# Three stage boundaries reordered, and the score tile of three recursion levels copied by ScalarE instead of VectorE

**Profiler page.** One profiled execution on the slowest core, in us unless ns is written; L12 is line 12 of the kernel. 1 busy time (PEld: TensorE's weight loads), 2 busy tenths in 40 slices (PEclk: granted clock), 3 DMA queues, 4 the chain that ended last, 5 costly groups with the idle time before them and its releaser, 6 DMA issues. The chain is left out here.

```text
span 1606.9 us, 22240 instructions
## 1 busy us (share of the span) xinstructions
PE 1357.5 (84%) x6951; PEld 850.1 (53%) x6952; DVE 735.5 (46%) x1712; ACT 483.4 (30%) x1027; POOL 485.9 (30%) x635
## 2 busy tenths in 40 slices
PE   5489999999589999899999991978887874889992
PEld 2245555554446545566666660555555563446661
DVE  5657777774542111022222224585858574522224
ACT  2337776776220111112221220303130302013332
POOL 2213333333006000022222211343333321445673
PEclk8759999999989999999999995999999977999996
DMA  3022222220092000101111106200000003302335
GB/s 105 7 74 55 53 56 66 53 55 4 15 399 89 1 0 13 55 30 36 37 35 39 33 27 200 109 0 1 1 0 1 1 1 101 74 17 78 95 96 180
DMA packets 48268, 92.10 MB, mean 57 GB/s; under 512 B 12700, under 2 KB 25180, under 8 KB 46044
## 3 DMA queue, kind: packets, MB, share of 16 engines
q1 hardware_dynamic: 37884, 68.50, 13.6%
q0 software_dynamic: 10304, 22.59, 4.7%
HBM read 69.09 MB, written 21.97 MB: 57 GB/s over the span
## 5 line engine op out<-in xcount | busy, mean ns | idle before, releaser
L523 DVE TENSOR_REDUCE attn_neg<-attn_bank_s 128x1 f32<-128x384 f32 (+3 forms) x352 | 206.0, 637 | 89.8 <-PE attn_bank_s L596 81.5
L551 ACT ACTIVATE attn_PT<-attn_bank_e 128x512 f32<-128x512 f32 (+1 forms) x352 | 181.2, 565 | 94.4 <-PE attn_bank_e L610 82.1
L1358 PE MATMUL m0r_gu<-m0w_up,m0r_xgT 128*128 x468 | 176.4, 527 | 0.0
L594 PE MATMUL attn_bank_s<-attn_KT,attn_QT 72*128 72x384 bf16 (+3 forms) x512 | 144.4, 317 | 5.6 <-DMA attn_KT<-attn_q 5.6
L1079 PE MATMUL m0s_gu<-m0s_XT,m_w_shared_gu 128*128 (+1 forms) x320 | 140.3, 599 | 3.9 <-DMA m_w_shared_d<-m_shared_d 3.9
L752 POOL DMA_INDIRECT m_xg<-m_xn,m_token x86 | 82.7, 962 | 183.4 <-DVE m_token L1009 102.0
L610 PE MATMUL attn_bank_e<-attn_QT,attn_KT 75*128 75x256 bf16 (+3 forms) x512 | 129.5, 307 | 2.2 <-DMA attn_QT<-attn_m 1.6
L1358 PEld LDWEIGHTS m0r_gu<-m0w_up,m0r_xgT 128*128 128x128 f32 x468 | 86.9, 192 | 78.1 <-issue 76.1
L491 POOL TENSOR_SCALAR_AFFINE_SELECT attn_PT<-attn_PT 128x512 f32<-128x512 f32 x128 | 81.2, 634 | 153.4 <-ACT attn_PT L551 153.4
L1314 DVE TENSOR_TENSOR m0r_h<-m0r_silu,m0r_gu 128x640 f32<-128x640 f32 x39 | 32.0, 822 | 179.5 <-ACT m0r_silu L1279 179.5
L596 PE MATMUL attn_bank_s<-maskq,identb 128*128 128x128 bf16 x512 | 104.4, 229 | 0.0
(11 more groups left out here) (305 smaller groups left out, 2357.7 us busy)
## 6 DMA issues: line engine op xcount, KB each, us to landing
m0w_up<-m_up SPq DMA_DIRECT2D x8, 1280.0 KB, 16.9
attn_QT<-attn_q SPq DMA_DIRECT2D x48, 192.0 KB
m1w_up<-m_up SPq DMA_DIRECT2D x4, 1408.0 KB, 15.6
m1r_pair<-m_y SPq DMA_DIRECT2D x16, 256.0 KB, 3.7
attn_q<-attn_SQ SPq DMA_DIRECT2D x16, 240.0 KB, 2.4
m_w_down_early<-m_down SPq DMA_DIRECT2D x4, 768.0 KB, 26.5
m_w_down_early<-m_down SPq DMA_DIRECT2D x4, 704.0 KB
m_w_shared_gu<-m_shared_gu SPq DMA_DIRECT2D x2, 1280.0 KB, 7.6
```

The lines of the kernel that those rows point to most:

```text
L523: dve.tensor_reduce(neg[:, g % 2].rearrange("p (a i) -> p a i", i=ST)[:, a0:a1, i], by_head(bank_s[at % BANKS_S], a1 - a0, (i + 1) * P), A ...
L551: act.activation(PT[:, (ST * g + j) % PTS, a0 * width:a1 * width], bank_e[at % BANKS_E][:, 0:(a1 - a0) * width], ACT.Exp, scale=SCALE).the ...
L594: pe.matmul(bank[:, at0:at0 + width], QT[0:STACK, m % RING, a, half, i * P:(i + 1) * P], KT[0:STACK, m % RING, half, 0:width], start=True, ...
L1358: mm = pe.matmul(gu[:, i, 0:n], xgT[:, u % 2, c * P:(c + 1) * P], W["up"][:, bass.ds(e, 1), c, col:col + n].rearrange("p a n -> p (a n)"), ...
```

**Starting point.**

| | before |
|---|---|
| median of 3 runs | 1607.91 us (1604.89 to 1613.38) |
| the profiled execution's time, its span | 1608.61 us, 1606.9 us |
| PE busy | 1357.5 us (84%) |
| DVE busy | 735.5 us (46%) |
| ACT busy | 483.4 us (30%) |
| POOL busy | 485.9 us (30%) |
| mean granted TensorE clock | 0.924 of full speed |

**Task.**

```python
x = x + causal_attention_with_rope(layernorm(x))     # 32 query heads, 8 key heads, head size 8
x = x + experts0(layernorm(x))                       # 8 routed, top 2, plus shared ones
x = x + rwkv6(layernorm(x))                          # the recurrence below
x = x + experts1(layernorm(x))                       # 16 routed, top 2, plus shared ones

def step(S, inp):                                    # rwkv6, per head of 64 channels, over the tokens
    r_t, k_t, v_t, d_t = inp
    kv = k_t[..., :, None] * v_t[..., None, :]
    y = einsum('bhj,bhji->bhi', r_t, S + u[None, :, :, None] * kv)
    return d_t[..., None] * S + kv, y
```

**Modification.** In the projections `normalise` runs two units ahead of `rotate`, the statistics and roots move with it, ACT moves values out before the first parts, and the second table is loaded after the second sequence's input. In the output projection DVE lays one more half ahead, and the loops are written out. `FirstSums` adds the first sequence tile by tile, with a semaphore for each. POOL no longer clears R and A; ACT does, by copies with scale 0, and only who needs it waits. In levels n = 4, 5 and 6 (h = 16, 32, 64) DVE's masked copy is left out and ACT copies the rectangles, 64 // h for each bank.

```diff
             statistics(0)
             normalise(0)
+            normalise(1)
+            statistics(1)
             for U in range(UNITS2 + 2):
-                if U + 1 < UNITS2:
-                    if (U + 1) % 2 == 0:
-                        normalise(U + 1)
-                    else:
-                        normalise(U + 1)
-                        if U // 2 + 1 < B:
-                            statistics(U // 2 + 1)
+                if U + 2 < UNITS2:
+                    normalise(U + 2)
+                    if U % 2 == 1 and (U + 3) // 2 < B:
+                        statistics((U + 3) // 2)
                 if U < UNITS2:
                     rotate(U)
...
                 if U < UNITS2:
+                    values_out(U)
                     part_out(U, 0)
-                    values_out(U)
...
-            sp.dma_start(sin[:], W["c_sin"]).then_inc(s["tables_loaded"], 16)
             for b in range(1, B):
+                if b == 2:
+                    sp.dma_start(sin[:], W["c_sin"]).then_inc(s["tables_loaded"], 16)
...
-            pairs(dve, lay, add)
+            lay(0, 0)
+            lay(0, 1)
+            for b in range(B):
+                for half in range(2):
+                    if 2 * b + half + 2 < 2 * B:
+                        lay(b + 1, half)
+                    add(b, half)
...
+        for t, T in enumerate(tiles if b == 0 else ()):
+            dve.wait_ge(self.paired_first[t], 16)
+            for k in range(2):
+                if k:
+                    dve.wait_ge(self.summed, 2 * t + 1)
+                dve.scalar_tensor_tensor(X[:, T, :], self.pair[T][:, k * D:(k + 1) * D], self.weight[:, T, k:k + 1],
+                                         X[:, T, :], ALU.mult, ALU.add).then_inc(self.summed, 1)
+            dve.wait_ge(self.summed, 2 * t + 2)
+            dve.bn_stats(self.halves[:, T, :], X[:, T, :]).then_inc(self.halved, 1)
...
-            for i in range(2):
-                pool.memset(Rs[i][:], 0.0).then_inc(s["zeros"], 1)
-            pool.memset(A[:], 0.0).then_inc(s["zeros"], 1)
...
+            def clear_other_head(R):
+                for a, rows in ((1, top), (0, bottom)):
+                    act.activation(R[rows, :, :, a, :].rearrange("p q t n -> p (q t) n"),
+                                   ident[rows, :].unsqueeze(1).to_broadcast([64, DC * ST, P]),
+                                   ACT.Copy, scale=0.0).then_inc(s["cleared"], 1)
...
                         if n:
                             dve.wait_ge(s["rr_made"], UP + m - DC + 1)
-                            read(dve, b, ("a", n - 1, q))
+                            if n <= BY_ACT:
+                                read(dve, b, ("a", n - 1, q))
...
+                        if n >= BY_ACT:
+                            continue
...
-                for _ in range(NL):
+                for n, h in enumerate(LEVELS):
+                    for q in range(DC if n >= BY_ACT else 0):
+                        key = ("a", n, q)
+                        read(act, b, ("a", BY_ACT - 1, q))
+                        filled(act, b, key)
+                        data = bk[key][:].rearrange("p (x n) -> p x n", n=64)
+                        into = A[:, q].rearrange("p t a n -> p (t a) n")
+                        for i in range(64 // h):
+                            rows = slice(2 * h * i, 2 * h * i + h)
+                            act.activation(into[rows, :, 2 * h * i + h:2 * h * (i + 1)], data[rows, :, h * i:h * (i + 1)],
+                                           ACT.Copy).then_inc(s["placed"] if i < 64 // h - 1 else bk.reads(key), 1)
                     yield
```

More of the change, by code:

```diff
@@ L148, in attention @@
         attention_output(nc, X, W, consts, heads, ln["halves"])
[L151 to L161, removed]
 def attention_projections(nc, X, W, consts, ln, heads, values):
@@ L335, in _ @@
             xT_out(0)
+            root_of(1)
             for U in range(UNITS2 + 1):
@@ L338, in _ @@
                     xT_out(U + 1)
-                    if (U + 1) % 2 == 1 and U // 2 + 1 < B:
-                        root_of(U // 2 + 1)
+                if U + 2 < UNITS2 and U % 2 == 1 and (U + 3) // 2 < B:
+                    root_of((U + 3) // 2)
                 if U < UNITS2:
+                    values_out(U)
                     part_out(U, 0)
-                    values_out(U)
                 if U:
@@ L697, in turned_out @@
                     act.activation(aoT[:, t, :], bank_t[t][:, 0:D], ACT.Copy).then_inc(s["aoT_made"], 1)
-            pairs(act, turned_out, lambda b, half: None)
+            for b in range(B):
+                for half in range(2):
+                    turned_out(b, half)
         @block.tensor
@@ L720, in project @@
                     mm.then_inc(s["y_psum"], 1)
-            pairs(pe, turn, project)
+            turn(0, 0)
+            for b in range(B):
+                for half in range(2):
+                    following = 2 * b + half + 1
+                    if following < 2 * B:
+                        turn(following // 2, following % 2)
+                    project(b, half)
 AHEAD = 4
@@ L1116, in __init__ @@
         self.paired = [shop.sem(f"paired_of{b}") for b in range(B)]
+        self.paired_first = [shop.sem(f"paired_first{t}") for t in range(ST)]
         self.summed, self.halved, self.aggr_made, self.veps_made, self.root_made, self.rstd_made = (
@@ L1124, in load @@
             self.pair[ST * b + t] = tile
-            sp.dma_start(tile, pair_of(self.y, ST * b + t)).then_inc(self.paired[b], 16)
+            sp.dma_start(tile, pair_of(self.y, ST * b + t)).then_inc(self.paired[b] if b else self.paired_first[t], 16)
     def combine(self, dve, b):
@@ L1130, in combine @@
         tiles = range(ST * b, ST * (b + 1))
-        dve.wait_ge(self.paired[b], 16 * ST)
-        for k in range(2):
+        if b:
+            dve.wait_ge(self.paired[b], 16 * ST)
+        for t, T in enumerate(tiles if b == 0 else ()):
[7 more added lines that the diff above has]
+            dve.bn_stats(self.halves[:, T, :], X[:, T, :]).then_inc(self.halved, 1)
+        for k in range(2 if b else 0):
             for t, T in enumerate(tiles):
@@ L1137, in combine @@
                                          X[:, T, :], ALU.mult, ALU.add).then_inc(self.summed, 1)
-        for t, T in enumerate(tiles):
+        for t, T in enumerate(tiles if b else ()):
             dve.wait_ge(self.summed, 2 * n + ST + t + 1)
@@ L1440 @@
 LEVELS = [1 << i for i in range(7)]
+BY_ACT = 4
 PAIR = 2
@@ L1552, in rwkv @@
         bk = Banks(shop, front_keys, back_keys)
-        names = ["zeros", "xn_made", "dx_made", "xx_made", "xf_made", "decay_made", "r_made", "rl_made", "rr_made",
+        names = ["zeros", "cleared", "placed", "xn_made", "dx_made", "xx_made", "xf_made", "decay_made", "r_made", "rl_made", "rr_made",
                  "kl_made", "tot_made", "halves_made", "state_made", "yv_made", "stats_made", "norm_made", "z_made"]
@@ L1659, in _ @@
         def _(dve):
-            dve.wait_ge(s["zeros"], UP + 5)
             def front(b):
@@ L1679, in front @@
                     read(dve, b, ("xT", t))
+                if b == 0:
+                    dve.wait_ge(s["zeros"], UP + 2)
                 dve.tensor_tensor(dx[:], xs[:, :, 0:S], xs[:, :, 1:S + 1], ALU.subtract).then_inc(s["dx_made"], 1)
@@ L1728, in back @@
                     dve.wait_ge(W["rwkv_loaded"], 16 * W["rwkv_loads"])
+                    dve.wait_ge(s["cleared"], UP + 5)
                 dve.wait_ge(s["decay_made"], UP + DC * (b + 1))
@@ L1857, in front @@
                                    ACT.Copy).then_inc(bk.reads(key), 1)
+                if b == 0:
+                    clear_other_head(Rs[0])
                 yield
                 yield
+                if b == 0:
+                    act.wait_ge(s["zeros"], UP + 2)
                 move(("lo",), lo[:], S, ACT.Tanh)
                 move(("hi",), hi[0:D_MIX], S, ACT.Tanh, rows=slice(0, D_MIX))
+                if b == 0:
+                    clear_other_head(Rs[1])
+                    columns = [P, DC * ST * PAIR, P]
+                    act.activation(A[:].rearrange("p q t a n -> p (q t a) n"), ident[:].unsqueeze(1).to_broadcast(columns),
+                                   ACT.Copy, scale=0.0).then_inc(s["cleared"], 1)
                 yield
@@ L1893, in back @@
                 move = mover(b)
-                for _ in range(NL):
+                if b:
+                    read(act, b - 1, ("out", ST - 1))
+                else:
+                    act.wait_ge(s["cleared"], UP + 5)
+                for n, h in enumerate(LEVELS):
[9 more added lines that the diff above has]
+                                           ACT.Copy).then_inc(s["placed"] if i < 64 // h - 1 else bk.reads(key), 1)
                     yield
@@ L1911, in _ @@
         def _(pe):
-            pe.wait_ge(s["zeros"], UP + 5)
             def start(b, key):
@@ L2015, in back @@
                 pe.wait_ge(s["r_made"], UP + 2 * DC * (b + 1))
```

(7 more changed lines are left out.)

**Estimate beforehand.** The prediction took PE to bound the whole span, with DVE setting the pace where the change acts. Its terms, 12 + 8 + 1 + 10 = 31 us, gave about 1578 us, set at 1580 us for new POOL waits, between 1568 and 1594 us.

**Outcome.** The edit saved 2.8% of the run time.

The changed kernel takes 1561.67 us (median of 4 runs, 1561.49 to 1571.8) against 1609.04 us before (4 runs, 1604.89 to 1613.38). The ratio is 0.9721, with a 95% interval of 0.9674 to 0.9768: 2.8% faster, or 47 us.

The account below looks back on a forecast made before the run.

Parts of the forecast that it names:

- all four places: Projections 12 us, output projection 8 us, start of the recurrence about 1 us, recursion levels 10 us.
- this term: Projections: rows made two units ahead remove most of DVE's 18.7 us wait for PE's projections; 12 us.
- Output projection: Laying one more half ahead hides most of PE's 11.2 us wait for rows DVE lays; 8 us.
- Start of the recurrence: Moving POOL's clearing gives nothing, since DVE's next work waits for a DMA at 990.96 us anyway.
- The sums tile by tile: Start of the recurrence: adding the first sums tile by tile gives about 1 us.
- Levels: Recursion levels without DVE's masked copies: PE next bound at 2.3 us against 3.3; 0.8 us for 12 levels, 10 us.
- The strongest way to a slower kernel: Coarse levels: PE at lower clock, 27 us less the 10 won, projections' waits merely moved; 1625 us; slower 0.02.
- The 2 us set aside: Whole kernel: some gains likely turn into waits for POOL, hence 1580 us instead of about 1578 us.

**Why the prediction was wrong.**

The forecast was 1580 us, between 1568 and 1594 us; the kernel takes 1561.67 us. The direction and all four places were right, and the sum was too small: 31 us were counted, and 2 us of these taken off again for new waits, where 47 us came.

**The main cause of the measured outcome is the order of VectorE's stream in the projections.** With normalised rows made two units ahead of the rotation, TensorE's projections are there when VectorE wants them: TensorE's wait for these rows fell from 29.5 to 13.5 us, and VectorE's wait for the projections from 18.7 us to nothing. That one reordering, put alone into the kernel before, took 20.8 us off (1588.21 against 1608.97 us); taken out of the changed kernel alone, it cost 18.1 us (1579.75 against 1561.67 us). ScalarE's order in the projections, put back alone, changed nothing that can be made out (1559.7 us). In the traces the projections shrank from 75.0 to 54.5 us, 20.5 of the 47 us.

The step that failed is this term. The prediction said "with these made two units ahead most of that wait can go; the wait for input and the last units stay. I count 12 us." But the 18.7 us were VectorE's wait for TensorE's projections and nothing else; the wait for input stood in a line of its own (8.1 us before, 7.1 us after). So a third was taken off for something that the row didn't hold, and the term that measured 20.5 us was put at 12 us. After the change nothing else held VectorE up: from 14 us on it was busy 39.14 of 58 us before and 37.86 of 38 us after (PE, PEld, DVE, ACT, POOL, then the clock, DMA share, GB/s):

```profile
14.00:72.00 58.00, 31.97 (x80) 17.08 (x80) 39.14 (x111) 19.28 (x62) 14.87 (x16) 0.80 0.00 2
```

```profile
14.00:52.00 38.00, 25.34 (x81) 14.34 (x79) 37.86 (x109) 19.36 (x62) 15.22 (x16) 0.90 0.01 3
```

With its stream without gaps, this stage ended when VectorE's work ended. Both numbers were there to be read beforehand: 46.44 us of busy time and 8.1 us of waiting for input make 54.5 us. That this is the measured time to the tenth is chance: the parts afterwards were 45.62 us, 7.1 us and 1.8 us of smaller gaps.

Output projection: 8 us were predicted, 10.4 to 10.6 us came. Laying one half later again, with everything else of the change kept, cost 11.4 us (1573.09 us) and brought TensorE's wait back (10.3 us, 2.0 us in the changed kernel). The mechanism was right; again a wait that vanished wholly had been counted in part.

Start of the recurrence: the clearing on ScalarE gave nothing, as predicted. VectorE's wait for the clearing went (8.89 us), and the wait for the DMA behind it grew from 4.21 to 9.48 us; from the reciprocal of the first normaliser to the next work of the chain it took 19.0 us against 19.5 us. The sums tile by tile gave 2.0 us, where 1 us was predicted.

Levels: 10 us were predicted, 0.8 us for each of 12 levels. With the masked copies moved back to VectorE the kernel took 1570.41 us, 8.7 us more, and the recurrence of the profiled execution 11.2 us more. In the levels that the change touches the term held: from the first total of h = 16 to the last total the four sequences won 9.2 us together (34.2 to 25.0 us), and the other traces agree (24.9 to 25.2 us where ScalarE copies in three levels, 33.7 and 34.0 us where VectorE copies in all). For the second sequence the two ends are, before and then after (start, busy us):

```profile
1142.74 0.16 DVE L1748 TENSOR_TENSOR rwkv_tot<-rwkv_tot 128x16 f32<-128x16 f32 x1
...
1151.08 0.15 DVE L1748 TENSOR_TENSOR rwkv_tot<-rwkv_tot 128x4 f32<-128x4 f32 x1
```

```profile
1106.24 0.16 DVE L1761 TENSOR_TENSOR rwkv_tot<-rwkv_tot 128x16 f32<-128x16 f32 x1
...
1112.41 0.14 DVE L1761 TENSOR_TENSOR rwkv_tot<-rwkv_tot 128x4 f32<-128x4 f32 x1
```

So 8.34 us became 6.17 us. A level takes 2.5 us there instead of 3.4, where the prediction had TensorE's two groups set the pace at 2.3 us. VectorE still sets it (busy 5.77 of 6.31 us in the second sequence, TensorE 4.84), and why its stream didn't get shorter by the whole of the copies is seen in the trace: without the masked copy, its scaling of K falls together with GpSimd's scaling of R, and the median time of that scaling goes from 409 to 834 ns; with the copies back on VectorE it is 408 ns again. The Trainium skill, "SBUF — State Buffer", section "Who interferes with whom", says that a VectorE instruction with two SBUF inputs contends with a GpSimd instruction that reads SBUF, and the trace agrees with it: 0.84 us beside GpSimd's scaling, 0.41 us without it.

Two things around these levels weren't counted. The four levels in front of them, which the change leaves alone, took 4.3 us more (67.0 to 71.3 us). Of that 2.4 us lie in the third sequence, where TensorE's mean granted clock was 0.55 in the 3 us from the first total on, against 1.00 before; the rest was not taken apart.

And 8.5 us were won behind the levels (169.7 to 161.2 us from the last total of a sequence to its first addition to X). There VectorE's last copies had made TensorE wait: its last wait for VectorE in front of that stretch, in the second sequence, fell from 1.24 to 0.63 us. In the 4 us behind the levels TensorE's mean granted clock had been 0.57 to 0.60 in the first three sequences, part of it at the lower of its two levels (third number from the end):

```profile
1069.47:1073.47 4.00, 4.00 (x11) 2.20 (x11) 1.52 (x4) 0.49 (x1) 0.48 (x1) 0.60 0.00 0
1151.23:1155.23 4.00, 4.00 (x10) 2.21 (x11) 1.44 (x3) 0.49 (x1) 0.49 (x1) 0.58 0.02 4
1232.98:1236.98 4.00, 4.00 (x10) 2.13 (x11) 1.42 (x3) 0.49 (x1) 0.60 (x1) 0.57 0.00 0
```

After the change it is 1.00 in all three. In the eight traces it was 1.00 in all 15 such stretches where VectorE's last copies are left out, and in 2 of 9 where they are not. With the copies back on VectorE, one sequence kept the full clock and took 43.55 us from there to its output, exactly as in the changed kernel; the two others had a mean clock of 0.57 and took 45.18 and 45.20 us. So the clock's share is 1.6 us in each of these. In the last sequence, which has no next one to overlap with, the stretch went from 34.2 to 30.6 us and the mean clock in it from 0.55 to 0.64; what part of these 3.6 us is clock alone was not taken apart. So the recurrence's 12.5 us, near the 10 us of the forecast, are a term that held and two that were not in the sum.

The strongest way to a slower kernel was TensorE at its lower clock in the coarse levels. There the clock was 1.00 in all four sequences of the changed kernel. It did fall in front of them, though: the third sequence, with 0.55 at its start, took 25.5 us for its levels, as long as before, while the other three took 22.8 to 24.4 us. In each of the three other traces with ScalarE's copies in three levels one sequence started at 0.50 to 0.53, and took 25.0 to 25.6 us.

The 2 us set aside for gains that turn into waits for GpSimd didn't come: in the projections ScalarE's wait for GpSimd fell, from 33.7 to 4.3 us.

The range failed with the sum: the terms for the projections, the output projection and the first sums all came out too small (8.5, 2.4 and 1 us), errors to one side add up, and the 8.5 us behind the levels weren't in the sum.

**What to carry to other kernels.**

Before a wait is cut to a part, look at what its row holds; a wait listed by its releaser already leaves out those for others. Where the change gives the engine that paces a stage a stream without gaps, predict that stage from below, as that engine's busy time plus its unavoidable start, and discount from there only for a resource whose own busy time comes near. And when work leaves a stream that holds TensorE up, look at the granted clock of the stretch behind it, and at whether the operations left there now meet another engine's.

**What the runs showed of the hardware.**

- The granted clock of the same code differs from one sequence to the next within one execution: a group of eight matmuls at the start of a sequence's levels took 3.82 us in one trace and 5.24 us in another; with the masked copies on VectorE the 4 us behind the levels held 21 matmuls at 1.00 and 10 at 0.57. A change of 1 to 2 us in a stage with gaps can be the clock's alone. The Trainium skill, "TensorE: Matmul & The Clock Gate", section "HAM oscillation — how this bites in real kernels", describes a TensorE that loses its clock again in waits for DMA between bursts of matmuls. The traces agree in that the slow group of eight stands behind a wait, here of 2.49 us for VectorE; but behind the same wait of 1.24 us in front of the stretch behind the levels one sequence kept the full clock and another lost it, so here the last wait alone doesn't decide it.
- Copies of plain rectangles from PSUM on ScalarE: in the changed kernel 16 x 128 elements (partitions x length) took 0.27 us, 32 x 256 took 0.37 us and 64 x 512 took 0.59 us. As both sides grew together, the runs don't tell which of them the time goes by. The four pieces of a bank at h = 16 cost 1.14 us, more than VectorE's one masked copy (0.69 us), on an engine that had nothing else to do.
- VectorE's masked copy of 128 x 512 took 0.7 us at block sizes of 4 and more, and 1.3 us at 1 and 2.
